# Moving layer norms of tiles 1 to 4 and two weight clips into the last expert items of a gated expert and ternary feed-forward kernel

## The chip, the cores and the metric

The kernel runs on one core of one Trainium2 chip. The metric is the device time of one execution in microseconds. The engines are named as in the profile: PE is TensorE, DVE is VectorE, ACT is ScalarE, POOL is GpSimd, SP is SyncE, which here only issues DMAs. A name such as SPq or DVEq stands for the instruction queue of that engine. L12 is line 12 of the kernel before.

## What is computed

There are 2048 tokens of 512 numbers. A first part adds an expert product to each token, a second part adds a feed-forward product with 8-bit activations and ternary weights.

```python
def act_quant(x):      # per token
    scale = 128 / clip(max(abs(x), axis=-1), 1e-5)
    return clip(round(x * scale), -128, 127) / scale
def weight_quant(w):   # per matrix
    scale = 1 / clip(mean(abs(w)), 1e-5)
    return clip(round(w * scale), -1, 1) / scale
...
h = layernorm(x)
for e in range(4):     # the expert of a token follows from its id
    y_e = (silu(h @ W_e.T) * (h @ W_e.T)) @ W_e        # W_e = ctx_2048[e], 512 x 512
x = x + tanh(g_xattn) * y_of_own_expert
h = layernorm(x)
gate = act_quant(h) @ weight_quant(w_gate).T           # 512 -> 2048
up   = act_quant(h) @ weight_quant(w_up).T             # 512 -> 2048
m    = hadamard_2048(silu(gate) * up)
out  = x + tanh(g_ffn) * act_quant(m) @ weight_quant(w_down).T   # 2048 -> 512
```

## The kernel before, in words

The tokens are sorted by expert and gathered as 16 tiles of 128 tokens into `xs`. Tokens stand on the partitions.

**Expert items.** The first part works through 19 items k = 0 to 18 (`NI` = 19): one for each tile, and three more for the tiles in which two experts meet. An item is a layer norm, four transposes on PE, an up product and a down product (`product`, L461, twelve matmuls each, with operands split in an upper and a lower half), a silu and a product between them (`act_mul`, L1083), and an update of the rows of `xs` (`update`, L1092). The loops over k stand in each engine's program: DVE at L1203 to L1267, ACT at L779 to L811, PE at L533 to L550, POOL at L385 to L394. Between them the feed-forward weights are loaded, rounded by ACT to int8 (`weight_round`, L747) and clipped to -1..1 by DVE into bf16 (`weight_clip`, L1160), in four chunks for each of the three matrices; matrix 2 is the down weight, and `wq_set` counts the chunks done.

**Feed-forward tiles.** The second part is a software pipeline over tiles t. Its `body(t, ...)` stands once in each engine's program, with four quarters n = 0 to 3. In body(t) PE does the gate and up product of tile t (L560, L567), the transposes and the last Hadamard factor of tile t - 2 (L423, L584), and the down product of tile t - 3 (L591); the other four levels of the Hadamard transform are done by DVE as additions and subtractions over the tile (`butterfly`, L1193 and L1201), for tile t - 1 in body(t), each followed by the next. DVE further multiplies silu(gate) by up (L1174), takes the row maxima of the Hadamard output `y` (L1274), and finishes tile t - 4 (L1295). ACT takes the silu out of PSUM (L854), copies the transposes (`mT`, L829) and the Hadamard output (`y`, L834) out of PSUM, and rounds y to int8 (L817) and widens it to bf16 (L822). POOL turns maxima into scales and issues the half-sum DMA that forms the last addition of the transform (L383). Bodies 1 to 3 and 14 to 15 are written out, 4 to 13 are a loop over pairs. Tile 0 is computed between the last items (`first_gate_up` on PE, `first_silu` on ACT, `multiply(0, 0, n)` and `levels` on DVE), and tile 1 as body(1) on PE and ACT and by the lines L1414 to L1429 on DVE, where also the update of item 18 and the rest of tile 0's transform stand.

**The layer norm of tile t for the feed-forward** is a chain over three engines: DVE `ln_stats` and `ln_aggregate` (L1118, L1123), POOL `ffn_scale` (three operations on one number for each partition, L343 to L349), ACT `ln_normalise` (L761), DVE `ln_max`, `ln_clip`, `ln_reciprocal` (L1127, L1132, L1136), POOL `ffn_factors` (L375, L376) and `x_int_scale` (L357), ACT `ln_round` (L766), DVE `ln_quantise` (L1142), and last a DMA transpose `turn_x` issued by SP (L275), for which the gate product of tile t waits. `ln_scale_first` (L1162) is max, clip and reciprocal with the integer scale also on DVE (L1168). The buffers of the chain alternate between tiles. Each engine and each queue works in the order of its program, so a waiting instruction holds all behind it.

**SP's order** is written out by hand: in turn t of L287 to L296, quarters 3, 0 and 1 of `turn_y` (the transposed, quantised Hadamard output that the down product reads), then `turn_x(t + 1)`, then quarter 2.

## Time and profile before

| | us |
|---|---|
| median of 3 runs | 421.14 |
| lowest and highest | 420.02 and 422.06 |
| the profiled execution's own time | 422.38 |
| its span from first to last instruction | 420.4 |
| PE busy | 390.6 (93%) |
| DVE busy | 365.4 (87%) |
| ACT busy | 291.2 (69%) |
| POOL busy | 178.7 (43%) |
| the chain that ended last: share of PE | 77% |
| the chain that ended last: share of DVE | 11% |

The profiled execution took 2.0 us more than its span. Its granted TensorE clock was 0.996 of full speed in the mean. All places in the trace are given as microseconds from the span's start. The expert items end at about 160, body(2) on PE begins at about 164, body(3) at 178, and the loop from body(4) on at 194; the last matmul ends at about 411.7. Busy times are means over stages that have different limits, so the stage around the change has to be read by itself. A busy time of an instruction is up to 0.1 us longer than the distance to the next start on the same engine, since neighbours overlap.

### The profile page before, as it was taken

What the parts mean: (1) busy time and instruction counts of PE and PEld (TensorE: products, weight loads), DVE (VectorE), ACT (ScalarE), POOL (GpSimd) and SP (SyncE); (2) the same over time, 40 slices, a digit from 0 to 9 for tenths busy, and PEclk for the clock granted to TensorE, in tenths of its full rate; (3) what the DMA queues carried; (4) which work ended last, traced back from release to release, by engine and by line L of the source; (5) the groups of instructions that cost most, each with busy time, mean ns of one, the idle gap of its engine ahead of it and who ended that gap; (6) DMA issues with size and microseconds to landing.
All of it is one profiled execution on the core that took longest, in us unless ns stands there. A gap on an engine that the chain in (4) does not pass through costs nothing.

```text
span 420.4 us, 7393 instructions
## 1 busy us (share of the span) xinstructions
PE 390.6 (93%) x2203; PEld 270.0 (64%) x2203; DVE 365.4 (87%) x652; ACT 291.2 (69%) x450; POOL 178.7 (43%) x208
## 2 busy tenths in 40 slices
PE   1899999999999999988999999999999999999891
PEld 0347788888887664755666666666666666667740
DVE  5788587679885889999999999999999999998980
ACT  4446686687784343667878878878878878877960
POOL 0667311014123202174475575575575575522021
PEclk9999999999999999999999999999999999999998
DMA  7759474065000001336255245255155155155241
GB/s 257 251 160 410 157 247 154 1 212 189 2 13 2 0 14 38 39 62 90 50 101 126 49 103 126 46 108 125 42 112 125 38 112 125 39 113 114 50 101 50
DMA packets 48968, 43.66 MB, mean 104 GB/s; under 512 B 42672, under 2 KB 42800, under 8 KB 46896
## 3 DMA queue, kind: packets, MB, share of 16 engines
q1 hardware_dynamic: 44224, 27.11, 23.4%
q0 software_dynamic: 4720, 16.26, 16.3%
q8 instruction: 13, 0.21, 0.2%
q14 instruction: 11, 0.09, 0.1%
HBM read 21.33 MB, written 4.19 MB: 61 GB/s over the span
## 4 chain that ended last, share of the span: by engine, by line
PE 77%; DVE 11%; issue 5%; DMA 4%; ACT 1%; POOL 0%; DVEq 0%; SPq 0%; POOLq 0%; ACTq 0%
PE bank L461 21%; PE bank L584 12%; PE bank L591 11%; PE bank L560 10%; PE bank L567 10%; PE bank L423 9%; DVE prod L1174 2%; DVE mixed L1201 1%; DVE ct_lo L964 1%; DMA xqT<-xq 1%; DMA xs<-x_dram,order 1%; PE bank L528 1%; DVE prod L1201 1%; PE bank L677 1%; DMA yqT<-yq 1%
## 5 line engine op out<-in xcount | busy, mean ns | idle before, releaser
L584 PEld LDWEIGHTS bank<-cst,mT 128*128 128x128 f32 x512 | 66.3, 191 | 14.1 <-issue 2.7
L584 PE MATMUL bank<-cst,mT 128*128 128x128 f32 x512 | 67.8, 276 | 4.0 <-ACT mT L829 4.0
L560 PE MATMUL bank<-wq,xqT 128*128 128x512 bf16 x240 | 61.6, 379 | 1.7 <-DMA xqT<-xq 1.7
L591 PE MATMUL bank<-wq,yqT 128*128 128x512 bf16 x240 | 61.3, 379 | 0.7 <-DMA yqT<-yq 0.7
L567 PE MATMUL bank<-wq,xqT 128*128 128x512 bf16 x240 | 61.6, 379 | 0.0
L829 ACT ACTIVATE mT<-bank 128x512 f32<-128x512 f32 x64 | 37.6, 592 | 18.4 <-PE bank L423 18.4
L406 POOL DMA_INDIRECT out_dram<-res,order x16 | 19.5, 1217 | 70.8 <-DVE res L1295 70.8
L817 ACT ACTIVATE y<-y,yqs 128x512 int8<-128x512 f32 x56 | 40.2, 717 | 9.9 <-POOL yqs L366 9.9
L854 ACT ACTIVATE sg<-bank,gate_s 128x512 f32<-128x512 f32 x60 | 41.0, 683 | 7.4 <-PE bank L560 7.2
L1174 DVE TENSOR_TENSOR prod<-bank,sg 128x512 f32<-128x512 f32 x64 | 43.4, 677 | 1.1 <-ACT sg L854 0.8
L834 ACT ACTIVATE y<-bank 128x512 f32<-128x512 f32 x64 | 37.6, 588 | 8.8 <-PE bank L584 8.6
L567 PEld LDWEIGHTS bank<-wq,xqT 128*128 128x128 bf16 x240 | 23.5, 98 | 28.3
L423 PE MATMUL bank<-cst,mixed 128*128 128x128 f32 x256 | 37.9, 273 | 0.2 <-DVE mixed L1193 0.2
L1274 DVE TENSOR_REDUCE ymax_part<-y 128x1 f32<-128x1024 f32 x30 | 36.3, 1211 | 2.1 <-ACT y L834 1.1
L423 PEld LDWEIGHTS bank<-cst,mixed 128*128 128x128 f32 x256 | 31.5, 141 | 10.2 <-issue 0.4
L1201 DVE TENSOR_TENSOR mixed<-prod 128x1024 f32<-128x1024 f32 x32 | 37.9, 1219 | 0.1
L1201 DVE TENSOR_TENSOR prod<-bfly 128x1024 f32<-128x1024 f32 x30 | 36.0, 1211 | 0.0
L822 ACT ACTIVATE yq<-y 128x512 bf16<-128x512 int8 x56 | 35.2, 629 | 0.6
L1201 DVE TENSOR_TENSOR bfly<-prod 128x1024 f32<-128x1024 f32 x30 | 35.3, 1217 | 0.0
L364 POOL TENSOR_SCALAR out_s<-yamax,down_c 128x1 f32<-128x1 f32 x13 | 28.6, 2197 | 15.6 <-DVE yamax L1285 15.6
L560 PEld LDWEIGHTS bank<-wq,xqT 128*128 128x128 bf16 x240 | 23.1, 98 | 18.3 <-issue 2.7
L591 PEld LDWEIGHTS bank<-wq,yqT 128*128 128x128 bf16 x240 | 23.1, 98 | 17.2 <-DMA yqT<-yq 1.1
(154 smaller groups left out, 810.2 us busy)
## 6 DMA issues: line engine op xcount, KB each, us to landing
mixed<-mixed POOLq DMA_DIRECT2D x15, 512.0 KB, 5.3
stage<-ctx_dram SPq DMA_DIRECT2D x4, 1024.0 KB, 7.5
stage<-wgate_dram SPq DMA_DIRECT2D x4, 1024.0 KB, 8.5
stage<-wup_dram SPq DMA_DIRECT2D x4, 1024.0 KB, 4.7
stage<-wdown_dram SPq DMA_DIRECT2D x4, 1024.0 KB, 4.7
yqT<-yq SPq DMA_TRANSPOSE x60, 2.4
cst<-consts_dram SPq DMA_DIRECT2D x1, 274.0 KB, 3.3
xs<-x_dram,order POOLq DMA_INDIRECT x16, 4.2
```

The costliest lines, as they stand in the source:

```text
L423: last = nc.tensor.transpose(bank_[:, c * P:(c + 1) * P], src(c), ident)
L461: last = nc.tensor.matmul(bank_[:, :], l[:, cols], r[:, ds(e * DC + c), :], start=(c == 0 and n == 0), stop=(c == DC - 1 and n == 2))
L560: last = nc.tensor.matmul(ps_gate[:, :], xqT[:, b, c, :], wq[:, 0, c * F + 512 * n:c * F + 512 * (n + 1)], start=(c == 0), stop=(c == DC - 1))
L567: last = nc.tensor.matmul(ps_up[n % 2][:, :], xqT[:, b, c, :], wq[:, 1, c * F + 512 * n:c * F + 512 * (n + 1)], start=(c == 0), stop=(c == ...
L584: last = nc.tensor.matmul(bank_[:, c * P:(c + 1) * P], mT[:, n % 2, c, :], had, start=True, stop=True)
L591: last = nc.tensor.matmul(ps_down[b][:, :], yqT[:, m, g, :], wq[:, 2, block_ * D:(block_ + 1) * D], start=(m == 0 and g == 0), stop=(m == ...
L817: nc.scalar.activation(y8[:, m % 2, :], y[:, b, 512 * m:512 * (m + 1)], ACT.Copy, scale=yqs[:, b:b + 1]).then_inc(yround_set, 1)
L829: nc.scalar.activation(mT[:, n % 2, :, :].rearrange("p c m -> p (c m)"), ps_mT[n % 2][:, :], ACT.Copy).then_inc(mT_set, 1)
L834: nc.scalar.activation(y[:, b, 512 * n:512 * (n + 1)], bank_[:, :], ACT.Copy).then_inc(y_set, 1)
L854: nc.scalar.activation(sg[:, n % 2, :], ps_gate[:, :], ACT.Silu, scale=gate_s[:, b:b + 1]).then_inc(sg_set, 1)
L1174: tt(prod[:, b, 4 * n:4 * n + 4, :].rearrange("p c m -> p (c m)"), up[n % 2][:, :], sg[:, n % 2, :], ALU.mult).then_inc(prod_set, 1)
L1201: return tt(dst[:, :, half], src[:, :, 0], src[:, :, 1], ALU.subtract if half else ALU.add)
```

## The change

DVE: clip chunk 1 of the down weight moves from item 16 to item 15, chunk 2 within item 16 from its end to a place ahead of `update(15)`, chunk 3 from item 17 to the end of item 16. `ln_quantise(1)` moves from item 17 to item 16, ahead of `update(15)`. Tile 2: its maxima and scale move from behind the items to the end of item 16, its quantise to item 17. Tile 4: statistics move from body(2) to item 17. Tile 3: its maxima and scale move from the end of the hand-written part to a place ahead of `update(18)`, its quantise from body(2) to behind `multiply(1, 1, 1)`. Tile 4: its maxima, from body(3), and its integer scale, from POOL, come ahead of body(2); its quantise moves from body(3) to body(2). ACT and POOL are moved to match: ACT rounds tile 1 an item earlier, normalises tile 2 one item earlier, rounds tile 2 and normalises tile 3 in item 17, rounds tile 3 and normalises tile 4 in body(1), and rounds tile 4 in body(2). POOL does `ffn_factors(2)` and `ffn_scale(4)` ahead of its loop. SP issues `turn_x(4)` first in turn 3. The number of operations stays the same but for the integer scale of tile 4, which goes from POOL to DVE. From tile 5 on the order of the work is that of before.

```diff
@@ -285,12 +285,14 @@
 
             turn_x(0)
             for t in range(NT + 1):
+                if t == 3:
+                    turn_x(4)
                 if t >= 4:
                     turn_y(t - 4, 3)
                 if t >= 3:
                     turn_y(t - 3, 0)
                     turn_y(t - 3, 1)
-                if t + 1 < NT:
+                if t != 3 and t + 1 < NT:
                     turn_x(t + 1)
                 if t >= 3:
                     turn_y(t - 3, 2)
@@ -393,12 +395,14 @@
                     ffn_factors(1)
                     n = ffn_scale(2, n)
             n = ffn_scale(3, n)
+            ffn_factors(2)
+            n = ffn_scale(4, n)
             for t in range(NT + 4):
                 if 3 <= t < NT:
                     y_int_scale(t - 3)
-                if 1 <= t and t + 1 < NT:
+                if 2 <= t and t + 1 < NT:
                     ffn_factors(t + 1)
-                    if t >= 3:
+                    if t >= 4:
                         x_int_scale(t + 1)
                 if t >= 4:
                     r = t - 4
@@ -411,7 +415,7 @@
                         pool.nop().then_inc(res_free, 1)
                 if 1 <= t < NT:
                     half_sum(t - 1)
-                if 2 <= t and t + 2 < NT:
+                if 3 <= t and t + 2 < NT:
                     n = ffn_scale(t + 2, n)
             pool.wait_ge(stored[0], 16 * (NT // 2))
             pool.wait_ge(stored[1], 16 * (NT // 2))
@@ -791,6 +795,7 @@
                     ln_normalise(0, 0)
                 if k == NI - 3:
                     first_silu(0)
+                    ln_normalise(2, 0)
                 if k == NI - 2:
                     first_silu(2)
                 a_upper(k)
@@ -803,12 +808,14 @@
                 if k == 13:
                     ln_round(0, 0)
                     ln_normalise(1, 1)
+                if k == NI - 4:
+                    ln_round(1, 1)
                 if k == NI - 3:
                     first_silu(1)
-                    ln_round(1, 1)
                 if k == NI - 2:
                     first_silu(3)
-                    ln_normalise(2, 0)
+                    ln_round(2, 0)
+                    ln_normalise(3, 1)
 
             def y_round(t, b, m):
                 q = t * NQ + m
@@ -860,11 +867,12 @@
                         y_widen(t_rnd, b_rnd, m)
                     if isinstance(t, int) and t == 1:
                         if n == 0:
-                            ln_round(2, 0)
-                            ln_normalise(3, 1)
-                    elif isinstance(t, int) and t == 2:
-                        if n == 0:
                             ln_round(3, 1)
+                        if n == 1:
+                            ln_normalise(4, 0)
+                    elif isinstance(t, int) and t in (2, 3):
+                        if t == 2 and n == 0:
+                            ln_round(4, 0)
                     elif xt and n == 0:
                         ln_normalise(t + 1, 1 - b)
                     elif xt and n == 2:
@@ -1228,6 +1236,9 @@
                 dve.wait_ge(item_done, k - 1)
                 if more:
                     stats(k + 2, b, st, tau_next)
+                if k == NI - 3:
+                    weight_clip(2, 2)
+                    ln_quantise(1, 1)
                 update(k - 1, tau=tau_update)
                 if more:
                     dve.wait_ge(item_done, k)
@@ -1247,11 +1258,14 @@
                 if k == NI - 3:
                     ln_stats(3, 1, st)
                     ln_aggregate(3, 1, st)
+                    ln_scale_first(2, 0)
                 if k == NI - 2:
                     multiply(0, 0, 2)
-                    ln_quantise(1, 1)
                     st.wait(level_a)
                     levels(1, 0)
+                    ln_quantise(2, 0)
+                    ln_stats(4, 0, st)
+                    ln_aggregate(4, 0, st)
                 if i == 3 and w < 3:
                     weight_scale(w)
                 if k == 14:
@@ -1262,8 +1276,8 @@
                 for j in range(8):
                     if k == (4, 5, 6, 7, 9, 10, 11, 12)[j]:
                         weight_clip(j // 4, j % 4)
-                for c in range(4):
-                    if k == (14, 16, 16, 17)[c]:
+                for c in (0, 1, 3):
+                    if k == (14, 15, 16, 16)[c]:
                         weight_clip(2, c)
             dve.wait_ge(item_done, NI - 1)
 
@@ -1304,7 +1318,7 @@
                     if ln and n == 3:
                         ln_quantise(t + 1, o)
                     if isinstance(t, int) and t == 2 and n == 1:
-                        ln_quantise(3, 1)
+                        ln_quantise(4, 0)
                     if rnd and n == 0 and gu:
                         y_step = y_max(t - 3, o, 1, (2, 4), s)
                     if bf:
@@ -1409,29 +1423,29 @@
 
             def flags(t):
                 return dict(gu=t < NT, bf=1 <= t <= NT, ym=2 <= t < NT, rnd=3 <= t, fin=4 <= t,
-                            ln=3 <= t < NT - 1, ln2=t < NT - 2)
-
-            ln_scale_first(2, 0)
+                            ln=4 <= t < NT - 1, ln2=3 <= t < NT - 2)
+
             multiply(1, 1, 0)
             st.wait(level_b)
             level = levels(1, 1)
+            ln_scale_first(3, 1)
             update(NI - 1)
-            ln_quantise(2, 0)
             dve.wait_ge(item_done, NI)
             st.wait(level)
             st.did(butterfly(0, 2, 0))
             multiply(1, 1, 1)
+            ln_quantise(3, 1)
             level = st.did(butterfly(0, 2, 1))
             multiply(1, 1, 2)
             st.wait(level)
             butterfly(0, 3, 1).then_inc(mixed_set, 1)
             dve.wait_ge(wq_set, 12)
             multiply(1, 1, 3)
-            ln_scale_first(3, 1)
+            ln_scale_first(4, 0)
             for t in range(2, 4):
                 before = st.n
                 body(t, t % 2, st, **flags(t))
-            base, per = st.n, st.n - before
+            base, per = st.n, st.n - before + 1
             with dve.Fori(2, NT // 2 - 1) as pair:
                 for b in range(2):
                     t = pair * 2
```

## Rows read from the trace of the kernel before

**Rows 1.** windows: window, its length, busy time of each engine, granted clock, DMA share, GB/s

```profile
178.14:196.03 17.89, 14.41 (x88) 9.33 (x89) 17.86 (x29) 13.06 (x23) 11.90 (x13) 1.00 0.43 66
211.71:383.64 171.93, 171.93 (x1054) 114.60 (x1052) 168.62 (x255) 139.86 (x241) 106.08 (x104) 1.00 0.43 91
```

**Rows 2.** timeline of PE: start, duration, engine, line, operation [idle before it, releaser]

```profile
156.14 0.51 PE L461 MATMUL bank<-ct_hi,aT_hi 128*128 x1 [1.00 <-DVE aT_lo L1087]
178.14 0.63 PE L423 MATMUL bank<-cst,mixed 128*128 128x128 f32 x4 [0.22 <-DVE mixed L1193]
184.67 1.13 PE L584 MATMUL bank<-cst,mT 128*128 128x128 f32 x8 [1.13 <-ACT mT L829]
188.58 1.13 PE L584 MATMUL bank<-cst,mT 128*128 128x128 f32 x8 [0.62 <-ACT mT L829]
196.03 1.03 PE L560 MATMUL bank<-wq,xqT 128*128 128x512 bf16 x4 [1.73 <-DMA xqT<-xq]
```

**Rows 3.** timeline of DVE, items 16 to 18, same columns

```profile
131.68 0.69 DVE L1083 TENSOR_TENSOR scratch<-bank,scratch 128x512 f32<-128x512 f32 x1 [1.80 <-ACT scratch L729]
136.09 0.75 DVE L1092 SCALAR_TENSOR_TENSOR xs<-bank,weight,xs 128x512 f32 x1 [2.30 <-PE bank L461]
142.74 0.69 DVE L1083 TENSOR_TENSOR scratch<-bank,scratch 128x512 f32<-128x512 f32 x1 [0.84 <-ACT scratch L729]
148.14 0.69 DVE L1087 TENSOR_TENSOR aT_lo<-bank,aT_hi 128x512 fp32r<-128x512 f32 x1 [1.52 <-ACT aT_hi L733]
149.34 0.42 DVE L1142 TENSOR_SCALAR xq<-xn 128x512 bf16<-128x512 f32 x1
152.01 0.68 DVE L1083 TENSOR_TENSOR scratch<-bank,scratch 128x512 f32<-128x512 f32 x1
```

**Rows 4.** timeline of DVE, work of the moved kinds and its neighbours

```profile
139.35 2.54 DVE L1160 TENSOR_SCALAR wq<-wq 128x2048 bf16<-128x2048 int8 x2
165.55 0.67 DVE L1127 TENSOR_REDUCE xmax<-xn 128x1 f32<-128x512 f32 x1
166.71 2.35 DVE L1201 TENSOR_TENSOR bfly<-prod 128x1024 f32<-128x1024 f32 x2
177.91 0.68 DVE L1118 BATCH_NORM_STATS2 ffn_stats<-xs 128x6 f32<-128x512 f32 x1
178.51 0.67 DVE L1174 TENSOR_TENSOR prod<-bank,sg 128x512 f32<-128x512 f32 x1
179.11 0.17 DVE L1123 BATCH_NORM_AGGREGATE ffn_mv<-ffn_stats 128x2 f32<-128x6 f32 x1
179.20 1.18 DVE L1274 TENSOR_REDUCE ymax_part<-y 128x1 f32<-128x1024 f32 x1
187.13 2.37 DVE L1201 TENSOR_TENSOR mixed<-prod 128x1024 f32<-128x1024 f32 x2
```

**Rows 5.** timeline of ACT, end of body(2) and body(3)

```profile
177.95 0.60 ACT L834 ACTIVATE y<-bank 128x512 f32<-128x512 f32 x1 [1.07 <-PE bank L584]
182.74 0.81 ACT L761 ACTIVATE xn<-xs,ffn_shift,ffn_rstd 128x512 f32<-128x512 f32 x1 [2.39 <-POOL ffn_shift L349]
186.08 0.72 ACT L817 ACTIVATE y<-y,yqs 128x512 int8<-128x512 f32 x1 [0.98 <-POOL yqs L366]
```

**Rows 6.** timeline of POOL, item 16 and body(3)

```profile
139.53 1.08 POOL L343 TENSOR_SCALAR ffn_var<-ffn_mv 128x1 f32<-128x1 f32 x1 [4.84 <-DVE ffn_mv L1123]
140.70 1.61 POOL L346 TENSOR_TENSOR ffn_rstd<-ffn_var,neg_half 128x1 f32<-128x1 f32 x1
183.53 2.28 POOL L364 TENSOR_SCALAR out_s<-yamax,down_c 128x1 f32<-128x1 f32 x1 [0.83 <-DVE yamax L1285]
185.79 0.26 POOL L366 TENSOR_SCALAR yqs<-yrec,up_s 128x1 f32<-128x1 f32 x1
```

**Rows 7.** chain of work that ended last, then landing times of L275

```profile
191.59 4.32 DMA xqT<-xq
...
DMA to landing us min/median/max: 2.4/2.5/4.3
```

## The prediction, written before the changed kernel was run

> **What bounds the kernel now.** I read the busy shares first, then the windows by stage, then the waits of PE, and then the timelines of the engines that PE waits for. The shares (PE 93%, DVE 87% of the span) mix two regimes. In the loop PE is busy for all of the 171.93 us from 211.71 to 383.64, at a granted clock of 1.00, and DVE for 168.62 [rows 1]. PE is the bound there, DVE has 3.31 us of air over 11 tiles, 0.30 a tile. In body(3), from 178.14 to 196.03, it is the other way: DVE works 17.86 of 17.89 us, PE only 14.41 [rows 1]. So work taken from DVE there can pay, and only as far as PE starts the loop sooner: what PE gains by the start of the loop it keeps to the end.
>
> PE's waits on the way there are 1.00 at 156.14 for `aT_lo`, 0.22 at 178.14 for `mixed`, 1.13 at 184.67 and 0.62 at 188.58 for the copy `mT` from ACT, and 1.73 at 196.03 for tile 4's transposed input [rows 2]. DVE is idle earlier, in the items: 1.80, 2.30, 0.84 and 1.52 us ahead of 131.68, 136.09, 142.74 and 148.14 [rows 3], four holes that end with PE's or ACT's own work. From 149.34 on it has hardly a gap.
>
> **What fills the holes of items 15 to 17.** One clip takes 2.54 / 2 = 1.27 us [rows 4], 1.2 by starts. Chunk 1 goes into the 1.80 hole. Chunk 2 and tile 1's quantise (0.42 [rows 3]) go into the 2.30 hole: 1.2 + 0.3 = 1.5, so `update(15)` still finds DVE free at 136.09. At the end of item 16 stood two clips; now the maxima and scale of tile 2, which take 166.71 - 165.55 = 1.16 us by starts [rows 4], and one clip. That is 0.04 us less, so the 0.84 hole stays. I cost all three edits at nothing. Their cover is DVE's wait for PE and ACT. Without it 1.2 + 1.5 + 1.2 = 3.9 us of DVE work would be on the path. Behind `update(15)` on DVE stand the normalise of item 18 and the product that PE's first up product waits for, so any delay there reaches PE at once. The inputs are early enough by two us or more: ACT rounds its last weight chunk, then tile 1, before its copies of item 16.
>
> ACT's added work in item 17 is one round of about 0.6 ahead of one normalise. It had 0.9 us free there, so `silu_h(18)` starts on time. In item 16 and in body(1) it waits for PE longer than the moved operation lasts. POOL's `ffn_factors(2)` now waits for the last silu of tile 0, with only `ffn_scale(4)` behind it. What that feeds, the normalise in body(1), is wanted nine us after DVE has made the statistics. The two queue moves cost nothing that I can find: POOL has no other item left, and `turn_x(4)`, first in SP's turn 3, waits for tile 2's gate and up products and the first gate product of tile 3, which are over by about 179.5, while the first `turn_y` waits for y at about 186.
>
> **Item 17 to body(2).** From 149.34 to 152.01 DVE does quantise(1), a level of tile 0's transform and a clip, 2.67 us [rows 3]. The quantise is now another tile's at the same price. The clip (1.2) goes, and tile 4's statistics come. These are 178.51 - 177.91 = 0.60 and 179.20 - 179.11 = 0.09 by starts [rows 4], with some 0.1 for waiting on their own result. So `act_mul(18)` comes 1.2 - 0.8 = 0.4 sooner at best; I take 0.3. The chain from there through `aT_lo` to PE's 1.00 us wait is DVE's, so item 18's down product starts 0.3 sooner and so do `update(18)` and tile 1's products. In front of `update(18)` stands tile 3's maxima (1.16) where tile 2's stood, and tile 3's quantise (0.3) moves up as tile 2's moves away. Nothing more is gained by body(2), and 0.1 is lost where `butterfly(0, 2, 0)` now stands directly behind the update that it waits for. DVE enters body(2) 0.2 us sooner, PE 0.3.
>
> **Body(2).** DVE loses the statistics and their sum, 0.60 + 0.09 = 0.69 us, and quantises another tile at the same price. It would reach the first maximum of tile 0's y at 179.20 - 0.2 - 0.7 = 178.3. That maximum needs ACT's copy of the last quarter, now 177.95 + 0.60 = 178.55 [rows 5], 0.3 sooner with PE: 178.25. The two arrive together; I take 0.85 of gain there and 0.3 for PE.
>
> **Body(3).** ACT's wait of 2.39 for tile 4's shift goes with the normalise [rows 5], and with it PE's 1.13. What is late next is the y step of tile 0. The chain is: maximum, two more operations, POOL's 2.28 and 0.26 us [rows 6], then ACT's rounding at 186.08, which even now waits 0.98 for POOL [rows 5]. ACT copies `mT` for quarter 2 only behind it. PE's product at 188.58 hangs on that copy [rows 2]. Nothing of the change lies within this chain, so it moves by the 0.85 of its start, to about 187.7. PE, no longer stopped at 184.67, stands ready at about 186.2 and waits 1.5 us instead of 0.62: much of the 1.13 comes back as a longer wait.
>
> From there to tile 4's gate product are 196.03 - 188.58 = 7.45 us, of which 1.73 are the wait for the transpose (1.9 by starts, since a matmul's listed end is late). The transpose was issued at 191.59 and took 4.32 to land [rows 7], against a median of 2.5. Now tile 4 is quantised in body(2) and its transpose goes out at about 179.5, so it lands well before 185 by either figure. DVE has lost 1.2 us more here (tile 4's maximum, the two small steps, quantise), so nothing else holds the gate product back: `mixed` of tile 2 comes at about 190.8, the last silu of tile 3 at 191.3. Then 7.45 - 1.9 = 5.55 us of PE work remain, with some 0.1 of small waits in it: gate product at 187.7 + 5.5 = 193.2.
>
> **Sum.** 0.85 of the y chain, 1.9 of the transpose, 0.1 of small waits: 2.9 us. The 0.3 and 0.69 of the earlier parts are inside the 0.85 and not added. DVE arrives with 0.2 + 0.7 + 1.2 = 2.1 us less and waits about 0.7 less for PE's and ACT's data in tile 4, which makes it as early as PE within 0.1; what lacks it makes up by its 0.30 a tile. The end part after 383.64 keeps its shape. The profiled execution would take 422.38 - 2.9 = 419.5. It lay 1.24 us over the median of the three runs, so I take the term off the median: 421.14 - 2.9 = **418.2 us**. Bounds: the transpose term can't be below 1.7 if anything is saved behind it, the y chain gives 0 (DVE's way no shorter) to 0.95 (the maximum at 178.25 instead of 179.20), and all of body(3)'s waits together, 0.22 + 1.13 + 0.62 + 1.73 = 3.70 with the 0.3 ahead, are the ceiling at 4.0. Below nothing the fillers can cost up to the 1.16 of one misplaced scale step.
>
> **A rule against the trace.** POOL's operations on a single number for each partition took 1.08 and 1.61 us while DVE clipped at 139.35 to 141.89, and 2.28 during two butterflies, but 0.26 for `yqs` under DVE's maximum [rows 4, 6]. So they are held by some of DVE's work and not by other. With the maximum of tile 4 gone, `yqs` comes beside `multiply(3, 1, 1)`, 0.6 us long, and right behind that stand 2.37 us of `mixed` butterflies [rows 4].
>
> The Trainium skill (SBUF — State Buffer, Who interferes with whom) says that a DVE instruction with two SBUF inputs, or in a two-port mode, and a GpSimd instruction that reads SBUF block each other for a whole instruction, whichever comes second. By that rule the multiply, whose one input is PSUM, leaves POOL free and the sum stays; did `yqs` slip past it, it would wait out a butterfly. The rows above agree with the rule. It speaks against the clip beside POOL's item scale at 133.9 too: by it item 18's scale would be later.
>
> **Rivals.** (1) *The POOL step is caught.* `yqs` misses the 0.6 us window and waits for up to 2.37 us of butterflies, or the clip holds item 18's scale past 136.9 by as much. For it: both windows are tight, 0.25 us for `yqs`. Against: the window opens with the end of the same operation that frees POOL. The y chain then is 2.37 - 0.85 = 1.5 later, the transpose and small waits still give 2.0: gain 0.5, 420.6 us. (2) *Only the queue wait goes.* The statistics don't shorten DVE's way to the maximum, since ACT's copy comes at 178.55 + 0.6, or PE's new 1.5 us wait is longer: gain 1.9, 419.2. (3) *Slower: DVE becomes the loop's bound.* PE enters the loop earlier than DVE; DVE's 0.30 a tile is all it has. If POOL's operations in the new phase hold DVE's butterflies, as DVE holds them, by more than 0.30 + 2.9 / 11 = 0.56 a tile, the gain is gone; at 0.75 a tile the loop ends 2.1 us later than before, 423.2. Against it: the loop's order is unchanged, and DVE's and PE's phases are tied by the y maximum each tile. (4) *The items slip.* The fillers of items 15 to 17 miss their holes by 1.16: 419.3.
>
> **How the numbers follow.** Forecast 0.65, with a range of its own of 417.1 to 419.3; rival 1 0.14, rival 2 0.10, rival 3 0.04, rival 4 0.07. About 0.5% (2.1 us, 419.0) is what a measurement of this kernel can tell from no change. Faster by more: 0.65 x 0.87 from the forecast and some 0.4 of rivals 2 and 4, 0.63. Slower by more: half of rival 3 and two hundredths for mishaps that I can't name, 0.04. Within: 0.33. The range of 8 in 10 goes down to 416.9, near the ceiling of 4.0, and up to rival 1's 420.7.
>
> **What would show it.** In the changed profile: PE's wait at the gate product of tile 4 gone and that product at about 193; its wait at 184.7 gone, and one of some 1.5 us, with ACT's `mT` as releaser, at about 187.7; POOL's `yqs` at 0.26 us behind the second butterfly; `update(15)` still at 136.1, behind some 0.8 of DVE idle; the first y maximum at 178.35; PE without a wait in the loop. I am wrong if `update(15)` or `act_mul(18)` is later than before, if `yqs` takes over a microsecond, or if PE waits for DVE or for `xqT` in bodies 4 to 6.

## The result, and the profile after

The changed kernel takes 419.7 us (median of 20 runs, 419.05 to 420.48), the kernel before 421.02 us (20 runs, 419.91 to 422.35). The ratio is 0.9968 with a 95% interval of 0.9958 to 0.9977: 1.3 us less, 1.0 to 1.8. I had forecast 2.9 us less. The two profiled executions differ by 2.6 us, twice the measured gain: 422.38 against 419.76 us, spans 420.4 against 417.8. So the first question is why a pair of profiles shows a gain that the timings don't.

The page of the changed kernel, its span and busy times:

```profile
span 417.8 us, 7359 instructions
...
PE 388.4 (93%) x2170; PEld 270.2 (65%) x2203; DVE 365.6 (88%) x653; ACT 291.3 (70%) x450; POOL 175.3 (42%) x207
```

PE's 388.4 us lack some matmuls: 2170 records stand beside 2203 weight loads, so the busy sums of PE don't compare here, and I read starts and waits. Lines that stood at L1058 and L1083 are now L1066 and L1091, the butterflies L1209, `mT` L836. PE's timeline, the waits that answer to [rows 2]:

```profile
156.04 0.49 PE L465 MATMUL bank<-ct_hi,aT_hi 128*128 x1 [1.00 <-DVE aT_lo L1095]
...
178.27 0.63 PE L427 MATMUL bank<-cst,mixed 128*128 128x128 f32 x4 [0.51 <-DVE mixed L1201]
...
188.05 1.13 PE L588 MATMUL bank<-cst,mT 128*128 128x128 f32 x8 [1.31 <-ACT mT L836]
...
193.37 0.81 PE L564 MATMUL bank<-wq,xqT 128*128 128x512 bf16 x3
```

PE's waits at 184.67 and 196.03 are gone, the one for `mT` that stood at 188.58 with 0.62 is now 1.31, and the one for `mixed` has grown from 0.22 to 0.51. The wait for `aT_lo` at 156 is still 1.00. Tile 4's gate product starts at 193.37. DVE around the moved work [rows 3, 4]:

```profile
131.36 0.69 DVE L1091 TENSOR_TENSOR scratch<-bank,scratch 128x512 f32<-128x512 f32 x1 [0.67 <-ACT scratch L733]
...
135.77 0.75 DVE L1100 SCALAR_TENSOR_TENSOR xs<-bank,weight,xs 128x512 f32 x1 [0.83 <-PE bank L465]
...
142.41 0.69 DVE L1091 TENSOR_TENSOR scratch<-bank,scratch 128x512 f32<-128x512 f32 x1 [0.99 <-ACT scratch L733]
...
150.55 0.69 DVE L1126 BATCH_NORM_STATS2 ffn_stats<-xs 128x6 f32<-128x512 f32 x1
...
151.28 0.18 DVE L1131 BATCH_NORM_AGGREGATE ffn_mv<-ffn_stats 128x2 f32<-128x6 f32 x1
...
151.91 0.69 DVE L1091 TENSOR_TENSOR scratch<-bank,scratch 128x512 f32<-128x512 f32 x1 [0.46 <-issue]
...
166.85 2.35 DVE L1209 TENSOR_TENSOR bfly<-prod 128x1024 f32<-128x1024 f32 x2
...
178.65 1.21 DVE L1288 TENSOR_REDUCE ymax_part<-y 128x1 f32<-128x1024 f32 x1
```

The holes of items 15 to 17 have taken the clips and the quantise: 0.67 and 0.83 us of idle are left of 1.80 and 2.30, and `update(15)` starts when PE's data is there. Ahead of 142.41 there is 0.99, where it had been 0.84. But from 150.55, where tile 4's statistics start, to 151.91, where item 18's product starts, are 1.36 us, and the last 0.46 of them DVE is idle. The chain of waits tells what it waits for:

```profile
151.28 0.08 DVE ffn_mv L1131
...
151.36 0.26 issue
...
151.62 0.19 DVEq L1066
...
151.87 0.05 issue
```

Behind the aggregate comes "issue", then 0.19 us of DVEq L1066, the queue's own register work for `tile_of(17)` at the head of item 18. The trace has two operations of the queue there: a TENSOR_LOAD that starts together with the aggregate, at 151.28, and takes 0.30 us, and the register operation behind it. It is not the engine that is late but its queue.

ACT's rounding and POOL's scales in body(3) [rows 5, 6]:

```profile
185.55 0.72 ACT L824 ACTIVATE y<-y,yqs 128x512 int8<-128x512 f32 x1 [2.01 <-POOL yqs L368]
```

```profile
129.65 1.09 POOL L345 TENSOR_SCALAR ffn_var<-ffn_mv 128x1 f32<-128x1 f32 x1 [1.46 <-DVE ffn_mv L1131]
...
133.56 1.08 POOL L320 TENSOR_SCALAR item_var<-item_mv 128x1 f32<-128x1 f32 x1 [1.82 <-DVE item_mv L1076]
...
183.01 2.27 POOL L366 TENSOR_SCALAR out_s<-yamax,down_c 128x1 f32<-128x1 f32 x1 [3.66 <-DVE yamax L1299]
...
185.26 0.26 POOL L368 TENSOR_SCALAR yqs<-yrec,up_s 128x1 f32<-128x1 f32 x1
```

ACT waits 2.01 us for POOL. `yqs` took 0.26 us, right behind the second butterfly. The windows of body(3) and of the loop [rows 1]:

```profile
178.27:193.37 15.10, 13.73 (x88) 9.56 (x90) 14.56 (x21) 10.47 (x19) 7.54 (x8) 1.00 0.36 72
...
209.08:381.00 171.92, 170.76 (x1033) 114.59 (x1053) 168.62 (x255) 139.86 (x241) 105.95 (x105) 1.00 0.43 92
```

The stretch to tile 4's gate product is 15.10 us long instead of 17.89. The loop is the same 171.92 with the same 168.62 of DVE.

### The profile page after: what moved, and what is told of

Its sections match the earlier page's. It is cut to its first block, busy times and chain, and to the rows that moved or that the text cites. A ratio compares the mean times of both kernels' runs of the same rounds, so it can differ in the third digit from the quotient of the medians.

```text
span 417.8 us, 7359 instructions
## 1 busy us (share of the span) xinstructions
PE 388.4 (93%) x2170; PEld 270.2 (65%) x2203; DVE 365.6 (88%) x653; ACT 291.3 (70%) x450; POOL 175.3 (42%) x207
## 4 chain that ended last, share of the span: by engine, by line
PE 78%; DVE 11%; issue 5%; DMA 3%; ACT 2%; POOL 1%; DVEq 0%; SPq 0%; POOLq 0%; ACTq 0%
PE bank L465 21%; PE bank L588 13%; PE bank L595 11%; PE bank L564 10%; PE bank L571 10%; PE bank L427 9%; DVE prod L1182 2%; DVE ct_lo L972 1%; DMA xs<-x_dram,order 1%; PE bank L532 1%; DMA yqT<-yq 1%; PE bank L681 1%; DVE bfly L1209 1%; DVE mixed L1209 1%; DVE xs L1100 1%
## 5 line engine op out<-in xcount | busy, mean ns | idle before, releaser
L571 PE MATMUL bank<-wq,xqT 128*128 128x512 bf16 x232 | 61.0, 379 | 0.4
L595 PE MATMUL bank<-wq,yqT 128*128 128x512 bf16 x227 | 59.3, 379 | 1.6 <-DMA yqT<-yq 0.8
L564 PE MATMUL bank<-wq,xqT 128*128 128x512 bf16 x231 | 59.8, 379 | 0.5
L836 ACT ACTIVATE mT<-bank 128x512 f32<-128x512 f32 x64 | 37.6, 592 | 17.9 <-PE bank L427 17.9
L1209 DVE TENSOR_TENSOR mixed<-prod 128x1024 f32<-128x1024 f32 x32 | 37.8, 1219 | 0.1
L366 POOL TENSOR_SCALAR out_s<-yamax,down_c 128x1 f32<-128x1 f32 x13 | 29.7, 2282 | 19.3 <-DVE yamax L1299 19.3
L1209 DVE TENSOR_TENSOR prod<-bfly 128x1024 f32<-128x1024 f32 x30 | 36.0, 1211 | 0.0
L1209 DVE TENSOR_TENSOR bfly<-prod 128x1024 f32<-128x1024 f32 x30 | 35.3, 1216 | 0.0
```

The lines of the kernel that those rows point to most:

```text
L564: last = nc.tensor.matmul(ps_gate[:, :], xqT[:, b, c, :], wq[:, 0, c * F + 512 * n:c * F + 512 * (n + 1)], start=(c == 0), stop=(c == DC - 1))
L571: last = nc.tensor.matmul(ps_up[n % 2][:, :], xqT[:, b, c, :], wq[:, 1, c * F + 512 * n:c * F + 512 * (n + 1)], start=(c == 0), stop=(c == ...
L595: last = nc.tensor.matmul(ps_down[b][:, :], yqT[:, m, g, :], wq[:, 2, block_ * D:(block_ + 1) * D], start=(m == 0 and g == 0), stop=(m == ...
L836: nc.scalar.activation(mT[:, n % 2, :, :].rearrange("p c m -> p (c m)"), ps_mT[n % 2][:, :], ACT.Copy).then_inc(mT_set, 1)
L1209: return tt(dst[:, :, half], src[:, :, 0], src[:, :, 1], ALU.subtract if half else ALU.add)
```

## The experiments

The start of the kernel varies: PE's up product of `first_gate_up(2)` in item 16, behind a wait of 0.84 us in every trace, starts at 138.08 in the execution profiled before and at 137.75 in the one after, and between 137.1 and 139.5 over all 18 traces. The change doesn't make this spread. Two of the moved clips already run ahead of this row, but in all 18 traces DVE's `update(15)` starts 1.99 us ahead of it, and the update before that one, which is ahead of everything that was moved, 11.26 or 11.27 ahead. So I read each trace from that row (the anchor) to the first pair of `mixed` transposes behind the loop (the loop's end; 383.64 before, 380.97 after), and from there to the end of the span, which is good to 0.1 us.

| kernel | anchor to loop's end | from there on | tile 4's transpose landed in |
|---|---|---|---|
| before (as shown, again, look 5) | 245.56, 245.36, 245.12 | 36.8 | 4.3, 4.2, 3.9 |
| before (look 3, look 4) | 243.94, 243.69 | 36.8, 36.7 | 2.5, 2.5 |
| before, half-sum held (two traces) | 244.13, 245.40 | 36.8, 36.9 | 2.5, 4.1 |
| changed (as shown, again) | 243.22, 243.26 | 36.8, 37.0 | not waited for |
| tile 4 put back (two traces) | 243.72, 243.67 | 36.8, 36.7 | 4.1, 4.1 |
| tile 4 put back, half-sum held | 242.52 | 36.8 | 2.5 |
| tile 4 put back, y scale on DVE | 242.80 | 37.3 | 2.5 |
| clips alone | 242.61 | 36.9 | 2.5 |
| changed, statistics later | 242.76 | 36.7 | not waited for |
| changed, y scale on DVE | 242.47 | 36.7 | not waited for |
| changed, both (two traces) | 242.03, 241.98 | 37.3, 37.5 | not waited for |

**The two kernels again.** No edit.

> The kernel before, unchanged, to see another of its executions. Theory A: the transpose of tile 4's input, which took 4.32 us to land in the profiled execution, usually lands in about 2.5 to 3 us, so PE waits 0 to 0.5 us at tile 4's gate product instead of 1.73, and the span is near 419.1 (the median less 2.0). Theory B: the transpose takes about 4.3 us again, PE waits about 1.7 there, and the 1.3 us by which the profiled execution exceeds the median lie elsewhere, ahead of item 15 or behind the loop. Ratio to the kernel before 1.000 by either.

Its profiled execution took 421.47 us, with the transpose landing in 4.2 us and a wait of 1.58. So theory A, by which the first profile was a rare one, seemed to fall. Its ratio to the kernel before is 1.0013 (1.0000 to 1.0027), its median 420.86 us.

> The changed kernel, unchanged. Both theories: ratio about 0.9968 to the kernel before; PE's wait for mT near 188 again 1.3 us, no wait at tile 4's gate product, place of that product relative to item 16's update 193.37 - 135.77 = 57.6 us within 0.3.

The ratio is 0.9973 (0.9953 to 0.9994), the wait for `mT` 1.32, and the gate product stands 57.7 us behind `update(15)`.

**Tile 4 put back.** The clips and tiles 1 to 3 stay moved, tile 4's chain goes back to the bodies.

```diff
-                if t == 3:
-                    turn_x(4)
...
-            n = ffn_scale(4, n)
...
-                    ln_stats(4, 0, st)
-                    ln_aggregate(4, 0, st)
...
-            ln_scale_first(4, 0)
...
-                            ln=4 <= t < NT - 1, ln2=3 <= t < NT - 2)
+                            ln=3 <= t < NT - 1, ln2=t < NT - 2)
```

> The changed kernel with tile 4's layer norm and the transpose order put back as before; the clips and tiles 1 to 3 stay moved. My theory: the gain is tile 4's, so this one is within 0.3 us of the kernel before (0.999 to 1.001), with PE's waits at 184.7 and 188.6 for mT and one for xqT back. Rival: the clips and tiles 1 to 3 carry the gain, and it is 1.0 us or more faster than before.

My theory fell. The ratio is 0.9956 (0.9940 to 0.9972), 418.48 us: no slower than the full change. PE's timeline:

```profile
166.09 1.16 PE L585 MATMUL bank<-cst,mT 128*128 128x128 f32 x8 [0.69 <-ACT mT L833]
...
182.62 1.13 PE L585 MATMUL bank<-cst,mT 128*128 128x128 f32 x8 [0.99 <-ACT mT L833]
...
186.53 1.13 PE L585 MATMUL bank<-cst,mT 128*128 128x128 f32 x8 [0.62 <-ACT mT L833]
...
193.76 1.03 PE L561 MATMUL bank<-wq,xqT 128*128 128x512 bf16 x4 [1.51 <-DMA xqT<-xq]
```

The three waits of body(3) are back, as expected, but no wait for `aT_lo` stands ahead of 166.09, and none for `mixed` at 178. DVE in item 17 shows why:

```profile
150.14 0.42 DVE L1142 TENSOR_SCALAR xq<-xn 128x512 bf16<-128x512 f32 x1
...
150.52 0.69 DVE L1083 TENSOR_TENSOR scratch<-bank,scratch 128x512 f32<-128x512 f32 x1
```

Item 18's product starts 0.38 us behind the quantise, with no idle, 12.87 us behind the anchor. In the full change it starts 14.16 behind it (151.91 - 137.75), in the kernel before 13.93 (152.01 - 138.08). So the statistics of tile 4 in item 17 took all that the clip had left there, and 0.2 more.

> The changed kernel with tile 4 put back, again, beside the others: 0.9956 of before if the first figure holds (1.8 us faster), thus no slower than the full change; rival: its first median came from few executions, and it is 0.9975.

The first figure holds: 0.9953 (0.9931 to 0.9975).

**The clips alone**, in the kernel before.

```diff
+                if k == NI - 3:
+                    weight_clip(2, 2)
                 update(k - 1, tau=tau_update)
...
-                for c in range(4):
-                    if k == (14, 16, 16, 17)[c]:
+                for c in (0, 1, 3):
+                    if k == (14, 15, 16, 16)[c]:
```

> The kernel before with the weight clips alone moved (chunk 1 to item 15, chunk 2 ahead of update(15), chunk 3 to the end of item 16). Theory F: the clip that leaves item 17 lets act_mul(18) start 1.1 us sooner, PE's wait of 1.00 at 156 goes, and the whole kernel is 0.8 to 1.2 us faster than before: the clips alone give most of what the full change gives. Rival: tile 2's maxima in front of item 18's update hold DVE back as before, and the gain is under 0.4.

Theory F holds: 0.9968 (0.9951 to 0.9985), 419.37 us, the full change's own ratio from three moved clips (chunk 2 moves within item 16). By the table they give 1.2 us where the transpose lands in 2.5 us (243.8 to 242.6). DVE goes from the last level straight to item 18's product, 12.86 behind the anchor, and PE's wait for `aT_lo` is gone:

```profile
149.40 1.29 DVE L1183 TENSOR_TENSOR prod<-bfly 128x512 f32<-128x512 f32 x2
...
150.64 0.69 DVE L1083 TENSOR_TENSOR scratch<-bank,scratch 128x512 f32<-128x512 f32 x1
```

**The half-sum held.** POOL issues the half-sum DMA of tile 2 only when tile 4's input has landed.

```diff
+                if t == 3:
+                    pool.wait_ge(xqT_set, 16 * 5)
                 if 1 <= t < NT:
                     half_sum(t - 1)
```

> The kernel before, with POOL's half-sum DMA of tile 2 held until tile 4's input has landed. All three profiled executions that have this transpose on the path show it landing in 4.1 to 4.3 us with that DMA issued 1.4 us behind it. Theory C: the half-sum's packets hold its last ones up; held, it lands in 2.5 us, and PE's wait of 1.6 to 1.7 at tile 4's gate product falls under 0.3 in the trace. Rival: instruction fetch or the two transposes ahead hold it up, and the landing stays over 4. For the timed runs: theory D, most executions without a profile have little of that wait, so the ratio is 0.999 to 1.000 and only the upper values (over 421.4) go; rival, they all have it, and the ratio is 0.9965.

> The same hold in the kernel with tile 4 put back. Theory D: median near the 418.5 of the kernel without the hold, with the values near 420 gone. Rival (all executions have the wait): 1.3 us under it, near 417.2.

In both traces the transpose landed in 2.5 us and PE's wait was gone, as theory C has it. But neither kernel was faster than without the hold: 1.0003 (0.9982 to 1.0024), and 0.9961 (0.9940 to 0.9981) against the 0.9956 of tile 4 put back. And the upper values did not go: 421.5 to 422.7 are still there in the first, 420.3 to 420.8 in the second. I took the first again:

> The kernel before with the half-sum held, again. By its trace the hold takes 1.35 us off; by the first timing it takes nothing (1.0003, interval 0.9982 to 1.0024). Theory D (the wait is in profiled executions alone): ratio 0.999 to 1.001 again, and the landing 2.5 us in the trace. Rival: 0.9968.

The ratio is 1.0006 (0.9992 to 1.0019), and this time the transpose took 4.1 us and PE waited 1.53, with POOL's half-sum behind the landing:

```profile
195.56 1.03 PE L562 MATMUL bank<-wq,xqT 128*128 128x512 bf16 x4 [1.53 <-DMA xqT<-xq]
```

```profile
195.73 0.90 POOL L383 DMA_DIRECT2D mixed<-mixed  x1 [6.21 <-DMA xqT<-xq]
```

So theory C falls: the half-sum's packets were not there, and the landing was late all the same. With it the hold says nothing for or against theory D, that most timed executions are without the wait. What D expected of the upper values did not come.

**The packet of the instruction queue.** Laid side by side, the traces differ in one thing. The DMA view of 2 us of the kernel before, from its transpose's issue on (queue: packets, MB, share of 16 engines; then the issue and its time to landing):

```profile
q1 hardware_dynamic: 823, 0.20, 124.7%
...
q8 instruction: 1, 0.02, 4.8%
...
xqT<-xq SPq DMA_TRANSPOSE x1, 4.3
```

> The kernel before again, for its trace. Theory G: tile 4's transpose takes 4.1 to 4.3 us to land where the one packet of the instruction queue q8 (0.02 MB on one DMA engine) starts within 2 us of its issue, and 2.4 to 2.5 us where it doesn't; so far nine traces of nine. With it PE waits 1.5 to 1.7 us at tile 4's gate product and the stretch from the second first_up product (137 to 138) to the end is 282.2 us; without it no wait and 280.7 to 280.9. Rival: the place of q8's packet and the landing don't go together here.

(Look 4 and look 5 had the same.) The 2 us from the issue on in look 3 and in look 5:

```profile
q1 hardware_dynamic: 868, 0.21, 50.2%
...
xqT<-xq SPq DMA_TRANSPOSE x1, 2.4
```

```profile
q1 hardware_dynamic: 805, 0.19, 105.4%
...
q8 instruction: 1, 0.02, 3.7%
...
xqT<-xq SPq DMA_TRANSPOSE x1, 3.9
```

Look 3 (420.3 us) has no packet of q8 there, look 4 (419.79 us) neither, and the transpose lands in 2.4 to 2.5 us; look 5 (422.33 us) has it and needs 3.9, a little under the 4.1 that I had put as the least, and PE waits 1.33. In look 3 PE goes from the product for quarter 2 to tile 4's gate product in 5.58 us, without a wait, where it needed 7.45 in the first trace:

```profile
188.08 1.13 PE L584 MATMUL bank<-cst,mT 128*128 128x128 f32 x8 [0.62 <-ACT mT L829]
...
193.66 1.03 PE L560 MATMUL bank<-wq,xqT 128*128 128x512 bf16 x4
```

Late landing and packet go together in all 12 traces in which this transpose goes out in body(3): 6 have both, 6 neither. The traces hold a wider test. Of the 288 transposes of `turn_x` in all 18 of them, 10 have a q8 packet starting within 2 us behind their issue, and these landed in 3.4 to 4.3 us. Of the other 278, 269 landed in 2.4 to 2.6. The last nine, 3.5 to 4.1, were all issued within 1.5 us behind a half-sum DMA, and no transpose issued so close behind one was on time.

In the first execution shown, q8's packet starts between 192.4 and 192.8, 0.8 to 1.2 us behind the issue. It moves 0.02 MB (0.21 MB over 13 packets by the page of the profile, so 16 KB each) and takes 1.5 us, which is the 4.8% of 16 engines' 2 us. In look 5 it takes 1.2 us (3.7%), and the landing is shorter by 0.4. The packets of q1, the queue of the transposes, are 823 against 868 in look 3, but take 124.7% of the 16 engines' time against 50.2%. I read this as packets that stand behind q8's on one of the 16 DMA engines; no run moved q8's packet by itself. It looks like program code: in the first trace q8 moves nothing from 217 to 358 us, while the loop is run. The Trainium skill (Advanced Engine Details and Errata, ISA Cache) gives an instruction cache line as 16 KB; by the packet's size the trace agrees. For which engine the packet is, and why it comes sooner in some executions, no run showed.

**Tile 0's y scale on DVE**, in the changed kernel, for body(3) alone.

```diff
-                if 3 <= t < NT:
+                if 4 <= t < NT:
                     y_int_scale(t - 3)
...
-                    if rnd and n == 1:
+                    if rnd and n == 1 and not (isinstance(t, int) and t == 3):
                         y_reciprocal(t - 3, o)
...
                         y_clip(t - 3, o, s, y_step)
+                        if isinstance(t, int) and t == 3:
+                            y_reciprocal(0, o)
+                            dve.wait_ge(yrec_set, 1)
+                            ts(yqs[:, o:o + 1], yrec[:, o:o + 1], up_s[:, 0:1], QB, ALU.mult, ALU.mult).then_inc(yqs_set, 1)
+                            ts(out_s[:, 0:1], yamax[:, o:o + 1], down_c[:, :], None, ALU.mult)
```

> The changed kernel, but the reciprocal, the integer scale and the output scale of tile 0's y are made on DVE right behind the clip of its maximum, instead of two of them on POOL. My theory: PE's remaining wait of 1.31 us near 188 hangs on POOL's 2.27 us operation under the butterflies; DVE makes the scale about 2 us sooner for 0.3 us of its own time, the wait goes, and the kernel is 0.8 to 1.2 us faster than the changed one (about 418.7), if DVE makes up what it then lacks against PE in the loop. Rival: DVE, which has only some 0.3 us of air for each tile, was the real limit in body(3); then PE meets waits for DVE in bodies 4 to 6 and the gain is under 0.3 us.

As expected: 418.64 us, 0.9958 (0.9945 to 0.9971), 1.0 us under the changed kernel of the same chip. The scale is made 0.45 us behind the maximum's clip, where POOL's came 2.6 behind it (185.26 - 182.70), and PE goes through 186.42 without a wait:

```profile
182.54 0.21 DVE L1299 TENSOR_SCALAR yamax<-ymax,up_s 128x1 f32<-128x1 f32 x1
...
182.99 0.21 DVE L1363 TENSOR_SCALAR yqs<-yrec,up_s 128x1 f32<-128x1 f32 x1
```

```profile
186.42 1.05 PE L588 MATMUL bank<-cst,mT 128*128 128x128 f32 x8
...
197.99 1.16 PE L588 MATMUL bank<-cst,mT 128*128 128x128 f32 x8 [0.32 <-ACT mT L836]
```

**Tile 4's statistics later**, behind the loop of items, in the changed kernel, alone and with the y scale on DVE.

```diff
-                    ln_stats(4, 0, st)
-                    ln_aggregate(4, 0, st)
...
+            ln_stats(4, 0, st)
+            ln_aggregate(4, 0, st)
             dve.wait_ge(item_done, NI - 1)
```

> The changed kernel with tile 4's statistics moved from item 17 to behind the loop of items, behind the last a_lower. Theory E: in item 17 they cost 1.36 us (150.55 to 151.91), 0.46 of it an idle in which DVE's queue can't run ahead past the wait for their own result, and this took all that the moved clip gave; moved behind a_lower(18) PE's wait of 1.00 at 156 goes and the kernel is 0.8 to 1.1 us faster than the changed one, about 418.6. Rival: they then push update(18) as far back, and it is within 0.3 of the changed one.

> Both: tile 4's statistics behind the items, and tile 0's y scale on DVE. If the two gains add, 1.0 each, about 417.6 to 417.8, no wait of PE over 0.7 from item 17 to the loop. If both are one limit (DVE's work up to the loop), no faster than one alone, 418.6.

Alone: 0.9962 (0.9942 to 0.9982), 0.5 us less from the anchor to the loop's end than the changed kernel and 0.3 less by the medians on the same chip (419.34 against 419.61), not the 0.8 to 1.1 that I had expected. In their new place the statistics take 0.83 us and no idle follows:

```profile
156.13 0.69 DVE L1126 BATCH_NORM_STATS2 ffn_stats<-xs 128x6 f32<-128x512 f32 x1
156.86 0.18 DVE L1131 BATCH_NORM_AGGREGATE ffn_mv<-ffn_stats 128x2 f32<-128x6 f32 x1
...
156.96 0.69 DVE L1182 TENSOR_TENSOR prod<-bank,sg 128x512 f32<-128x512 f32 x1
```

The 1.00 for `aT_lo` is gone, but half of it comes back: `mixed` is waited for 1.08 us at the start of body(3) instead of 0.51. The two together: 418.2 us, 0.9938 (0.9917 to 0.9960), and again:

> The best version so far, again: 0.9938 of before if the first figure holds (0.9917 to 0.9960), so 2.0 to 2.8 us faster than before and over 1 us faster than the changed kernel.

418.38 us, 0.9931 (0.9906 to 0.9956): 2.6 to 2.9 us under the kernel before, and lower than either alone by the medians. PE's waits there:

```profile
159.38 1.04 PE L564 MATMUL bank<-wq,xqT 128*128 128x512 bf16 x4 [0.19 <-ACT sg L861]
...
177.51 0.63 PE L427 MATMUL bank<-cst,mixed 128*128 128x128 f32 x4 [1.07 <-DVE mixed L1201]
...
197.39 1.16 PE L588 MATMUL bank<-cst,mT 128*128 128x128 f32 x8 [0.32 <-ACT mT L836]
```

Its traces lose 0.5 us of it behind the loop (37.3 and 37.5 us against 36.8), where PE waits 0.47 longer for a transposed quarter of y. Over the anchor to the end of the span the traces have 279.4 us for the two together, 279.3 for the y scale alone and 279.4 for the statistics alone, so by them the gains don't add. The intervals of the timings overlap; whether the two beat the y scale alone is open.

> Tile 4 put back, and tile 0's y scale on DVE. If the y chain is what holds PE in body(3) here too, PE's 0.62 for mT goes and tile 4's quantise and transpose come sooner by up to 1 us: 417.5 to 418.0. Rival: with tile 4's steps still in body(3) DVE is the limit there, and 0.3 us more of its work makes it no faster, or slower by 0.3.

The rival holds: 0.9961 (0.9945 to 0.9977), no faster than without. PE's wait for `mT` only moves, to 1.15 us in quarter 3.

## Why the prediction was wrong

Direction and range held; the size was off by more than a factor of two. Two steps failed, both in the same direction: the 1.9 us of the transpose were taken in full off the median though only a part of the executions have them, and item 17, which was to make DVE 0.3 us sooner, made it 0.2 later, which is most of why only 0.2 came of the 0.85 of the y chain. In the profiled pair, counted from the anchor, PE's product for quarter 2 comes 0.2 sooner (50.50 to 50.30) and the way from there to the gate product is 2.1 shorter (7.45 to 5.32). Against look 3, whose transpose was on time, that way is shorter by 0.3 only (5.58 to 5.32).

**The transpose, 1.9 us.** That the wait goes was right, and that nothing else takes its place behind 188 too: the 5.3 us to the gate product stand where I had 5.5. What failed is that I took its size from the one profiled execution, where the landing of 4.32 us stood beside a median of 2.5 in the same row. The landing is late in some executions only. Over the five traces of the unmodified kernel the stretch up to the loop's end is 245.1 to 245.6 with the late landing and 243.7 to 243.9 without. Against the changed kernel's 243.2 the gain is 2.1 us or so in the first case and 0.6 in the second. The measured 1.3 lies between; an estimate from these three numbers is (1.3 - 0.6) / (2.1 - 0.6), about half of the executions. The timings bear that out for the first series and say less for the others. The highest of the 29 timed executions of the changed kernel is 420.48 us, so the kernel before should stay under some 421.1 where the landing is on time. Over that lie 9 of its first 20 executions, but 35 of 128 over all series; where they were 3 of 22, the medians are 0.7 us apart (420.29 and 419.61). This is an estimate too, since the start of the kernel varies as well: the profiled execution with the statistics later took 420.9 us, 1.6 over its median, with its anchor at 139.49 and nothing late behind it. With it falls a sentence of the sum: that the profiled execution lay 1.24 us over the median was no constant to be carried over. About 1.5 us of an execution like that one are the late landing itself, the very term that I then took off the median.

**Item 17, 0.3 us sooner.** I costed tile 4's statistics at 0.8: two distances between starts from body(2) and 0.1 for the wait. That is a fair price for the step itself (0.83 behind the items). But in item 17 `tile_of(17)` stands behind the wait for the statistics' own step. The queue comes to it only when the wait is over, and 0.46 us of idle are the price: 1.36 in all, against the 1.2 of the clip that left. `act_mul(18)` is 0.2 later instead of 0.3 sooner, and behind it `aT_lo`, `update(18)` and body(2) (DVE's entry is 29.10 behind the anchor, 28.63 before). What I called the "1.2 - 0.8" was -0.2. This was my own sign of being wrong, `act_mul(18)` later than before; the start times alone (151.91 against 152.01) hide it, since this execution reached the anchor 0.33 us sooner. The clips alone, where this step stands by itself, gave 0.9968.

**The y chain, 0.85 us.** It follows: the maximum is at 178.65, 40.90 behind the anchor instead of 41.12, so 0.2 sooner and not 0.85. Body(2) gave its 0.69, the entry was 0.5 late. The mechanism was right. It starts with that maximum, POOL's 2.27 and 0.26 us are in it, ACT's rounding waits for POOL (2.01 us), `mT` for ACT, and PE for `mT`: 1.31 us where I had 1.5. The y scale on DVE takes out exactly this wait and gives 1.0 us by the timings, 0.8 from the anchor to the loop's end.

**The fillers** cost nothing, as said: `update(15)` at 135.77 behind 0.83 us of idle. I had put all of the gain on tile 4, though, and the clips as something that only made room. They are the part that pays by itself: PE's 1.00 for `aT_lo`. The norms of tiles 1 to 3 add 0.1 (242.6 to 242.5, one trace each). Tile 4's part, by the table, gives 0.45 us (243.7 to 243.2) where its transpose would have been late and costs 0.7 (242.5 to 243.2) where it would have been on time. That is why tile 4 put back came out no slower.

**The lock.** `ffn_var` took 1.09 us beside the clip at 129.48, item 18's `item_var` 1.08 beside the clip at 133.39 where it had taken 0.19 before, and `yqs` 0.26 beside the multiply. The Trainium skill's rule (SBUF — State Buffer, Who interferes with whom) lets DVE work with two SBUF inputs or in a two-port mode hold a GpSimd instruction, and not a multiply whose one input is PSUM; the trace agrees. The scale of item 18 was held as I had feared, but was done by 135.34, ahead of `update(15)`, and cost nothing: rival 1 did not come. Of the other rivals, 4 and 2 are nearest in size. Rival 4 gives 2.9 - 1.16 = 1.7 us, so its 419.3 should have been 419.4; its slip came, but in item 17 and not in the holes. Rival 2 (1.9) has DVE's way to the maximum not shortened, which is nearly so, though for another reason; 3 did not come: the loop kept DVE's 3.3 us of air and PE never waited in it.

That 193.2 was forecast for tile 4's gate product and 193.37 came is partly luck: this execution reached the anchor 0.33 us sooner, which stands in for much of what item 17 had lost.

## What to carry to other kernels

Before a wait goes into a sum, look at the spread of its releaser: a DMA that landed in 4.3 us where its kind lands in 2.5 is a term of one execution, to be entered with a chance, and a second trace of the unmodified kernel costs less than the error. When a small step with a wait for its own result is moved on an in-order engine, look at what its queue has to do next; in front of a register load the step cost 1.36 us here, in front of a multiply 0.83. And time the parts of a bundle by themselves: here three moved clips gave what the whole bundle gave, and its other steps came to about nothing together.

## What the runs showed of the hardware that was not expected

One packet of the instruction queue, 16 KB and 1.0 to 1.5 us long, goes with a landing of 3.9 to 4.3 us for a transpose that otherwise takes 2.5: in the 6 traces where it started within 2 us of the issue, and not in the 6 others where the transpose went out in body(3). It is not the only thing that can do so: in the changed kernel the same transpose goes out at 179.83, without such a packet but 1.4 us behind the issue of tile 1's half-sum, and takes 4.0 us, off the path.

DVE stood idle for 0.46 us behind `ln_aggregate` where a register load came next in its queue, and for none where the next was a multiply (0.83 us for the whole step). The load starts with the aggregate, and its 0.30 us and the 0.19 of DVEq L1066 fill the time to the next start.
